# Second attention stage: wider VectorE and ScalarE operations, full-precision queries, and a new order of steps

### What does this kernel compute?

```python
# the expert layer before it: h = gelu(xt @ W1 + b1); y = sum_e gates[e] * (h @ W2[e] + b2[e])
lat = layernorm(latents, ln_l_w, ln_l_b)
ctx = layernorm(context, ln_c_w, ln_c_b)
q = (lat @ Wq); k, v = split(ctx @ Wkv)            # 16 heads of 64
attn = clip(q @ k.T * D ** -0.5, -11, 11)
attn = softmax(attn)
out = (attn @ v) @ Wo + bo
# after it: fp4 linear layers; the weights are quantized in blocks of 16 and turned on the chip
```

### What was edited?

The clip, the cast and the low half of the second attention now take both score tiles of an iteration in one operation of 128x1024 (in the last iteration still two of 128x512), and the low half is formed by VectorE alone. There are six exponential buffers for four. The query weights are used in float32 with a float32 normalized x, and are not split in halves; their load comes earlier. Two query tiles are projected ahead of the first scores, and each iteration's exponentials come ahead of the casts of the iteration before. A small exponential stands at the end of the experts. Several steps move: splits of weights and of the keys in the layers ahead of the experts, one value tile from ahead of the experts to behind them, the transposes of the fp4 weights to the last iterations, the products `m3` and `bias3` of the fourth attention behind `gateup2`, and the first half's addition of the projection ahead of the end of the second half's.

```diff
--- before.py
+++ after.py
@@ -46,8 +46,8 @@
 
 
 WEIGHTS = [("L0x", 4 * D), ("L0g", ER + E), ("L0b", D), ("lora", D), ("L1g", E), ("L2k", INNER), ("L2v", INNER)]
-WEIGHTS += [("L3k", D), ("L3v", D), ("L2q", INNER), ("L3q", D), ("L3r", E), ("L3gate", N3), ("L3up", N3), ("L2o", INNER), ("L3d", N3)]
-WHOLE = ("L2o", "L3d")
+WEIGHTS += [("L3k", D), ("L3v", D), ("L3q", D), ("L3r", E), ("L3gate", N3), ("L3up", N3), ("L2q", INNER), ("L2o", INNER), ("L3d", N3)]
+WHOLE = ("L2q", "L2o", "L3d")
...
@@ -88,8 +88,8 @@
 
 LOADS = [("L0x", "L1g"), ("L2k", "L2k"), ("L2v", "L2v")]
 EARLY_LOADS = len(LOADS)
-LOADS += [("L3k", "L3r"), ("L3gate", "L3up"), ("L2o", "L3d")]
-WHOLE_LOAD = len(LOADS) - 1
+LOADS += [("L2q", "L2q"), ("L3k", "L3r"), ("L3gate", "L3up"), ("L2o", "L3d")]
+QUERY_LOAD, WHOLE_LOAD = EARLY_LOADS, len(LOADS) - 1
 
...
@@ -106,12 +106,12 @@
 
 
 
-WHOLE_TURNS = ("f1", "a3")
+WHOLE_TURNS = ("f1", "a2", "a3")
 
 HU = 2
 NU = E * M1 // HU
 NH = 6
-NS = 4
+NS = 6
 NPR = 6
 NR = 3
 NC = NJ // 2
...
@@ -147,34 +144,37 @@
     o += [("norm", "c")] + both("leaky") + both("square0") + [("piece", 0), ("piece_low", 0), ("exp_scale", 0)]
     o += [("gates_x", 0), ("bias", 0)] + both("exp0") + both("mix0") + [("bias_low", 0), ("gates_bias", 0), ("norm_end", "c")]
     o += [("gate_tanh", 0), ("rec", 0), ("piece", 1), ("piece", 2), ("piece", 3)] + both("weigh0") + [("piece_low", 1), ("piece_low", 2)]
-    o += both("turn_w0") + [("turn_c", 0)] + both("gates0") + [("turn_c_low", 0), ("piece_low", 3), ("k", 0)]
-
-    o += both("combine0") + [("norm", "f0"), ("piece", 4), ("k_low", 0), ("norm_end", "f0"), ("piece_low", 4)] + turn("f0")
-    o += [("logits0", 0), ("base_x", 0), ("piece", 5), ("piece_low", 5), ("route", "0"), ("lora_scale", 0)] + both("lora") + both("base0")
-
-    o += [("k", 1)] + both("add_base0") + [("norm", "a1"), ("k_low", 1), ("k", 2), ("norm_end", "a1")]
-    o += [("norm", "f1"), ("k_low", 2), ("k", 3), ("norm_end", "f1"), ("v", 0), ("v", 1)] + turn("f1")
-    o += [("k_low", 3), ("v_low", 0), ("logits1", 0), ("v_low", 1), ("route", "1"), ("h", 0), ("h", 1), ("h", 2)]
-
-
-    fill = [pieces(6 + 2 * e, min(8 + 2 * e, len(PIECES))) for e in range(E)]
+    o += both("turn_w0") + both("gates0") + [("turn_c", 0), ("piece_low", 3)]
+
+    o += both("combine0") + [("norm", "f0"), ("piece", 4), ("norm_end", "f0"), ("piece_low", 4)] + turn("f0")
+    o += [("turn_c_low", 0), ("logits0", 0), ("base_x", 0), ("route", "0"), ("piece", 5), ("lora_scale", 0)] + both("lora") + both("base0")
+
+    o += [("k", 0), ("k", 1)] + both("add_base0") + [("norm", "a1"), ("k", 2), ("norm_end", "a1")]
+    o += [("norm", "f1"), ("k_low", 0), ("k", 3), ("norm_end", "f1"), ("v", 0)] + turn("f1")
+    o += [("k_low", 1), ("k_low", 2), ("logits1", 0), ("route", "1"), ("h", 0), ("h", 1), ("h", 2), ("k_low", 3), ("v_low", 0), ("piece_low", 5)]
+
+
+    fill = [range(6 + 2 * e, min(8 + 2 * e, len(PIECES))) for e in range(E)]
+    early = (2, 2, 2, 2, 3, 3, 3, 0)
     for e in range(E):
-        o += [("h", u) for u in (2 * e + 3, 2 * e + 4) if u < NU] + [("o", e)] + fill[e] + weight_ops(2)
-        o += ([("add_o", e - 1)] if e else []) + weight_ops(2)
-
-    o += [("v", 2), ("v", 3), ("k3", 0), ("v3", 0), ("add_o", E - 1)]
-
-    o += [("norm", "a2"), ("v_low", 2), ("norm_end", "a2"), ("v_low", 3)] + turn("a2") + [("k3_low", 0), ("bq", 0)]
-    o += [("q", 0), ("s", 0), ("e", 0), ("q", 1)]
+        o += [("h", u) for u in (2 * e + 3, 2 * e + 4) if u < NU] + [("o", e)] + [("piece", i) for i in fill[e]] + weight_ops(early[e])
+        o += [("piece_low", i) for i in fill[e]] + ([("add_o", e - 1)] if e else []) + weight_ops(early[e] and 2)
+
+    o += [("exp_table", 0), ("v", 1), ("v", 2), ("v", 3), ("k3", 0), ("v3", 0), ("add_o", E - 1)]
+
+    o += [("norm", "a2"), ("v_low", 1), ("norm_end", "a2"), ("v_low", 2)] + turn("a2") + [("v_low", 3)] + [("k3_low", 0), ("bq", 0)]
+    o += [("q", 0), ("q", 1), ("s", 0), ("e", 0), ("q", 2)]
     for n in range(NI + 3):
-        o += [("q", n + 2)] * (n + 2 < NC) + [("p", n)] * (n < NI) + [("s", n + 1), ("e", n + 1)] * (n + 1 < NI)
-        o += [("av", n - 1), ("heads", n - 1)] * (0 <= n - 1 < NI) + [("turn_o", n - 2)] * (0 <= n - 2 < NI) + [("proj", n - 3)] * (0 <= n - 3 < NI)
-        o += [("turn_w", n - 3)] * (3 <= n < 6) + [("m3", 0), ("bias3", 0)] * (n == 6)
-
-    o += [("add_proj", 0), ("stats", ("f2", 0)), ("quant_x", (0, 0, 1)), ("add_proj", 1), ("stats", ("f2", 1)), ("quant_x", (1, 0, 1))]
+        o += [("s", n + 1), ("e", n + 1)] * (n + 1 < NI) + [("p", n)] * (n < NI) + [("q", n + 3)] * (n + 3 < NC)
+        o += [("turn_w", 0)] * (n == NI)
+        o += [("av", n - 1), ("heads", n - 1)] * (0 <= n - 1 < NI) + [("turn_w", 1)] * (n == NI)
+        o += [("turn_o", n - 2)] * (0 <= n - 2 < NI) + [("proj", n - 3)] * (0 <= n - 3 < NI)
+        o += [("add_proj", 0), ("stats", ("f2", 0)), ("quant_x", (0, 0, 1))] * (n == NI)
+
+    o += [("turn_w", 2), ("add_proj", 1), ("stats", ("f2", 1)), ("quant_x", (1, 0, 1))]
     o += [("quant_x", (j, i, i + 1)) for i in (1, 2) for j in range(TT)] + [("norm", ("f2", j)) for j in range(TT)]
     o += [("quant_x", (j, i, i + 1)) for i in range(3, QX_OPS - 2) for j in range(TT)] + [("quant_x", (j, QX_OPS - 2, QX_OPS)) for j in range(TT)]
-    o += both("abs_x") + turn("f2") + [("gateup2", 0), ("quant_h", (0, 0, 1)), ("gateup2", 1), ("quant_h", (1, 0, 1))]
+    o += both("abs_x") + turn("f2") + [("gateup2", 0), ("quant_h", (0, 0, 1)), ("gateup2", 1), ("quant_h", (1, 0, 1)), ("m3", 0), ("bias3", 0)]
     o += [("quant_h", (j, i, i + 1)) for i in range(1, QH_OPS - 2) for j in range(TT)] + [("quant_h", (j, QH_OPS - 2, QH_OPS)) for j in range(TT)]
     o += both("abs_h") + both("gate2") + both("turn_h") + both("down2") + [s for j in range(TT) for s in (("add_down2", j), ("stats", ("a3", j)), ("center", ("a3", j)), ("norm", ("a3", j)))]
 
...
@@ -396,12 +396,13 @@
         OF, OTF = area([2, T], F32), area([NR, T], F32)
         RC = area([2, 2 * TT], F32)
         FMAX, FSCALE = area([TT, I2P // FB], F32), area([TT, I2P // FB], F32)
-        AT3 = area([TT, N3], F32)
+        AT3 = STAGE[:, AT["L2k"][0]:AT["L2k"][0] + TT * N3].rearrange("p (a b) -> p a b", a=TT)
         Q2H, Q2L = (HF[:, 2 * i:2 * i + 2, :].rearrange("p a b -> p (a b)").bitcast(F16).rearrange("p (a b) -> p a b", a=NC) for i in range(2))
         S3, P3 = (HF[:, 4 + i, :].rearrange("p (a b) -> p a b", a=TT) for i in range(2))
         FH, FM, FHT = (sb(n, [P, TT, I2P], F32) for n in ("fp4_hidden", "fp4_hidden_tanh", "fp4_hidden_turned"))
         P3T = sb("p3_turned", [P, TT, T], F32)
         AF, A3F = sb("hidden3", [P, TT, N3], F32), sb("hidden3_turned", [P, TT, N3], F32)
+        SPARE = sb("spare", [P, TT], F32)
         STEP = sb("fp4_step", [P, TT, I2P], BF16)
         QMAG = sb("fp4_weight_step", [P, NQ], F32)
 
...
@@ -444,6 +445,13 @@
             return GATE[:, 4 * ffn + layer:4 * ffn + layer + 1]
 
         col = lambda t, n: t[:, n * P:(n + 1) * P]
+
+        def p_parts(k):
+
+            return [(2 * k, 2)] if k < NI - 1 else [(2 * k, 1), (2 * k + 1, 1)]
+
+        def some(t, u, n):
+            return t[:, u, :] if n == 1 else t[:, u:u + n, :]
 
        ...
@@ -528,10 +536,6 @@
                     pool.wait_ge(EV["ctx_one_high"], 1)
                     g.tensor_tensor(C1L[:, :, 0:D], CTX[:, :].rearrange("p (t d) -> p t d", d=D), C1H[:, :, 0:D], ALU.subtract)\
                         .then_inc(EV["ctx_one_low"], 1)
-                if step == "p":
-                    u = 2 * k
-                    pool.wait_ge(EV["p_high"], u + 1)
-                    g.tensor_tensor(PL[:, u % NPR, :], EF[:, u % NS, :], PH[:, u % NPR, :], ALU.subtract).then_inc(EV["p_low_pool"], 1)
 
...
@@ -574,11 +578,7 @@
                 if step == "turn":
                     n, j = k
                     if n == "a2":
-
-                        b = until_filled(act, "turn", k)
-                        a.activation(col(QTF, j), b[:, 0:P], ACT.Identity, bias=vec("ln_l_b"), scale=vec("ln_l_w"))
-                        a.activation(col(QTH, j), b[:, 0:P], ACT.Identity, bias=vec("ln_l_b"), scale=vec("ln_l_w"))\
-                            .then_inc(EV["qT_high"], 1)
+                        high(("turn", k), col(QTF, j), "qT_whole", bias=vec("ln_l_b"), scale=vec("ln_l_w"))
                     elif n in WHOLE_TURNS:
                         high(("turn", k), col(QTF, j), "qT_whole")
...
@@ -636,19 +636,23 @@
                     z.then_inc(EV["gelu"], 1)
                 if step == "q":
                     high(("q", k), Q2H[:, k, :], "q_high", n=2 * T, scale=SCALE2)
+                if step == "exp_table":
+
+                    act.wait_ge(EV["constants"], 2)
+                    a.activation(SPARE[:, :], MHALF[:, :], ACT.Exp)
                 if step == "e":
                     for u in (2 * k, 2 * k + 1):
                         if u >= NS:
```

(46 more changed lines are left out.)

### What did one profiled run look like?

The page is one execution under the profiler, slowest core; times in us unless marked ns, Lnnn a source line. Parts: engine busy times, 40 slices in busy tenths (PEclk is TensorE's granted clock), DMA queues, the critical chain, the costliest instruction groups (busy, mean ns, idle before and its releaser), DMA issues.

```text
span 145.1 us, 2615 instructions; the slowest of 8 cores (144.2 to 145.1 us)
## 1 busy us (share of the span) xinstructions
PE 103.4 (71%) x912; PEld 79.2 (55%) x912; DVE 101.9 (70%) x337; ACT 74.6 (51%) x176; POOL 22.2 (15%) x46
## 2 busy tenths in 40 slices
PE   0156754597999999997297689997257077768973
PEld 0134423264899999994175568876122065354562
DVE  1657898699439595658428889978767966665770
ACT  3469452144996644415769889993022220414440
POOL 7340001011000000001003453351210002003000
PEclk9999999999999999999959999999965555555699
DMA  3799999991000000000000000000000000000001
GB/s 97 142 298 281 318 327 309 353 320 80 0 0 0 5 0 0 0 0 2 5 0 0 5 0 5 0 5 0 2 0 0 0 0 5 2 0 0 0 0 36
DMA packets 3136, 9.42 MB, mean 65 GB/s; under 512 B 484, under 2 KB 1124, under 8 KB 3124
## 3 DMA queue, kind: packets, MB, share of 16 engines
q1 hardware_dynamic: 3124, 9.26, 21.1%
HBM read 9.13 MB, written 0.13 MB: 64 GB/s over the span
## 4 chain that ended last, share of the span: by engine, by line
PE 42%; DVE 27%; ACT 18%; issue 7%; DMA 2%; POOL 2%; SPq 0%; ACTq 0%; DVEq 0%
PE bank L1272 10%; PE bank L1264 10%; PE bank L1157 5%; ACT experts L651 5%; PE bank L1143 3%; PE bank L1145 3%; PE bank L1144 3%; DVE experts L1034 3%; ACT experts L644 3%; DMA ctx_turned<-ctx_turned_dram 2%; DVE stats L730 2%; PE bank L1410 2%; POOL rstd L522 1%; PE bank L1375 1%; DVE weights_lo L876 1%
## 5 line engine op out<-in xcount | busy, mean ns | idle before, releaser
L634 ACT ACTIVATE hidden<-bank,vectors 128x256 f32<-128x256 f32 x32 | 13.0, 479 | 8.6 <-PE bank L1264 8.4
L1157 PE MATMUL bank<-identity,normed 128*128 128x128 f32 x14 | 5.1, 422 | 16.7 <-DVE normed L863 10.4
L1272 PE MATMUL bank<-experts,hidden 128*128 128x128 f32 x128 | 16.4, 279 | 0.0
L1272 PEld LDWEIGHTS bank<-experts,hidden 128*128 128x128 f32 x128 | 16.0, 192 | 0.5
L1264 PE MATMUL bank<-qT_affine,experts 128*128 128x256 f32 x64 | 15.4, 386 | 0.0
L1157 PEld LDWEIGHTS bank<-identity,normed 128*128 128x128 f32 x14 | 2.4, 169 | 19.5 <-issue 5.9
L534 POOL TENSOR_TENSOR experts<-experts 128x512 f16<-128x512 f32 x8 | 9.3, 1162 | 21.3 <-ACT experts L651 21.3
L1264 PEld LDWEIGHTS bank<-qT_affine,experts 128*128 128x128 f32 x64 | 11.6, 190 | 1.4
L876 DVE TENSOR_TENSOR weights_lo<-weights_stage,weights_hi 128x512 f16<-128x512 f32 (+3 forms) x12 | 7.4, 641 | 6.6 <-ACT weights_hi L554 6.6
L522 POOL TENSOR_TENSOR rstd<-var_eps,minus_half 128x2 f32<-128x2 f32 x5 | 3.5, 701 | 53.9 <-DVE var_eps L838 33.4
L1034 DVE TENSOR_TENSOR experts<-experts 128x512 f16<-128x512 f32 x8 | 9.9, 1232 | 2.1 <-ACT experts L651 2.1
(11 more groups left out here) (279 smaller groups left out, 291.0 us busy)
## 6 DMA issues: line engine op xcount, KB each, us to landing
experts<-experts_dram SPq DMA_DIRECT2D x8, 512.0 KB, 13.5
weights_stage<-weights_dram SPq DMA_DIRECT2D x2, 512.0 KB, 7.2
weights_stage<-weights_dram SPq DMA_DIRECT2D x1, 832.0 KB, 21.8
weights_stage<-weights_dram SPq DMA_DIRECT2D x1, 708.0 KB, 20.3
weights_stage<-weights_dram SPq DMA_DIRECT2D x1, 640.0 KB, 21.4
fp_weight_rows<-fp_rows_dram SPq DMA_DIRECT2D x1, 576.0 KB, 18.0
weights_stage<-weights_dram SPq DMA_DIRECT2D x1, 424.0 KB, 6.2
bias_rows<-bias_rows_dram SPq DMA_DIRECT2D x1, 131.2 KB
```

Source lines behind the costliest of these rows:

```text
L634: z = a.activation(HF[:, k % NH, i * T:(i + 1) * T], b[:, i * T:(i + 1) * T], ACT.Gelu, bias=VEC[:, m:m + 1], scale=1.0)
L1157: i = nc.tensor.transpose(b[0:rows, n * P:(n + 1) * P], src, IDENT[:, :])
L1272: mm(col(b, j), HF[:, u, h:h + P], w2(k, m), start=m == 0, stop=False)
```

### What were the times without the change?

| What | Value |
|---|---|
| time, median of 3 runs | 147.37 us (147.13 to 154.44) |
| profiled execution, own time / span of the slowest core | 147.29 us / 145.1 us |
| busy over the span | PE 103.4 us, DVE 101.9 us, ACT 74.6 us, POOL 22.2 us |
| 46 to 60 us (experts), 14.0 us long | PE busy 14.00, DVE 10.19, ACT 7.53 |
| 84 to 88 us (second attention), 4.0 us long | PE 3.32, DVE 3.59, ACT 3.56, POOL 1.44 |
| 88 to 108 us, 20.0 us long | PE 14.26, DVE 16.83, ACT 11.77, POOL 6.03 |
| exponential of 128x512 (L644, ACT), 16 times | 590 ns each |
| GpSimd's low half of 128x512 (L534), 8 times | 1162 ns each |
| division of 128x256 (L1040) and its reciprocal (L1038), DVE, 8 times | 425 ns and 171 ns each |
| copy of the turned output 128x256 (L545, ACT), 8 times | 384 ns each |
| four affine copies of the turned x on ACT (L579, L580), two per tile | from 68.60 to 70.12 us |
| table load ahead of the first exponential (L644, ACT) | 1283 ns, between 72 and 74 us |

### What happened to the run time?

Change in run time: -1.2%.

The changed kernel takes 145.43 us (median; 145.2 in the shortest run), the kernel before 147.25 us in the same series. The ratio is 0.988, with a 95% interval of 0.9857 to 0.9903: faster, by 1.8 us, and less than 2%. The forecast was 141.6 us. Each kernel ran four times, and one of its runs was slow (154.44 us before, 153.23 after); the ratio is that of the other three.

A forecast was written before the change was run, and what follows sets the result against it. It took the second attention, no engine full, as bound by a ring of waits, the experts by TensorE. Gains of 2.1 + 1.5 + 1.5 + 0.6 + 0.4 = 6.1 us, less 0.3 for gaps, gave 141.6 us, between 138.4 and 145.0.

The forecast's parts named there:

- gaps: Whole kernel: 0.3 us added to the summed forecast for gaps between the engines, from 141.3 to 141.6 us.
- the one ahead of the experts: Ahead of the experts: weight split and key halves off VectorE's path, 1.5 us, and a value tile moved away, 0.6 us.
- the overlap of the attention's engines: Second attention: 2.1 us from overlapping VectorE and ScalarE and a narrower last low half, up to 0.4 us from earlier addition.
- the sum of the busier engine's operations: Second attention: VectorE's sum 2.55 us, ScalarE's 2.6 us per iteration instead of 2.78; 8 iterations gain about 0.2 us each.
- the last, narrow iteration: End of the second attention: 0.5 us gained as the last low half is 128x512.
- the earlier addition: Second attention's projection: the first half's addition, moved earlier, brings up to 0.4 us.
- The price of the low half: Second attention: a 128x1024 low half on VectorE alone costs about 1.2 us, no more than VectorE pays now.
- weight splits and key halves: Ahead of the experts: a 0.69 us weight split and the key halves leave VectorE's chain, gaining 1.5 us with its cast.
- a value tile moved behind the experts: Front of the experts: a value tile of 0.6 us leaves it, gaining 0.6 us.
- One affine copy per tile and no low half of x: Start of the second attention: one 0.35 us affine copy per tile instead of two, no x low half, about 1.0 us.
- the second query tile: Start of the second attention: it fills the 1.46 us wait for the first query tile's halves, put at 0.5 us.
- the table load: Start of the second attention: it ran beside other waits, so moving it brings nothing.

### Why was the forecast wrong?

The direction was right, faster; the size was not: the forecast's terms came to 6.1 us, less 0.3 us for gaps, and 1.8 us were measured (147.25 to 145.43 us; 141.6 us was the forecast). By the median of the eight cores 0.3 us was won up to the end of the experts, 1.0 us from there to the first query product of the second attention and 1.6 us in the attention; 1.0 us was lost again behind it. The step that failed most is the one ahead of the experts, 2.1 us forecast and 0.3 measured: work taken off VectorE's path was counted as time won, and by the trace TensorE's queue took its place. The next is the overlap of the attention's engines, 2.5 us forecast and 1.6 measured: scores wait on TensorE behind the product with the values, which gave a period of 2.94 us for the 2.6 forecast.

**The attention's period: operations right, ring missed.** The forecast took the period of an iteration as the sum of the busier engine's operations, about 2.6 us for 2.78, since "the two engines overlap". The wide operations cost what was forecast (low half 1226 ns, clip 692, cast 1054). But the period became 2.94 us: scores stood on TensorE behind the product with the values, which waits for VectorE's low half, and ScalarE's exponentials waited 4.1 us in all for scores. That the order of the scores costs this is shown: with the scores moved two iterations ahead and nothing else changed the period fell to 2.42 us, ScalarE's wait to 0.8 us and the stretch from the first scores to the last addition of the projection went from 28.48 to 27.48 us in every core. A ring was left there too, of 4.85 us for two iterations, through the product, the transpose and ScalarE. That kernel took 143.49 us; the other 1.0 us of its gain over the changed kernel lay in the tail behind the attention (41.22 us for 42.26) and is not the ring's. With casts put ahead of exponentials, as before, the same wide operations form a ring of cast, low half and clip of 3.09 us; so exponentials first was worth 1.2 us, and wide operations without it would have been a step back in the steady iterations. The forecast's sum also left out the query tiles, 687 ns of VectorE and 603 ns of ScalarE for each.

**What the 1.6 us of the attention are.** Only half of them stand where the forecast put its gain. By the medians 0.8 us lies ahead of the first low half (5.7 us after the first scores before, 4.84 after), 1.05 us between the first iteration's low half and the last's, and the end is 0.3 us longer. The first part the forecast does not have, and at least 0.6 us of it goes with TensorE's clock: before, the granted clock had fallen to half on all eight cores at 70.3 to 72.2 us, and the first exponential came 1.47 us after the first scores; with the full clock of the changed kernel it came after 0.86 us. TensorE had little to do ahead of the fall, from about 67.4 to 70.5 us only 0.6 us of transposes in the slowest core; now its first query product comes 1.4 us sooner. That this kept the clock up is argued, not shown by a run. The other part comes from the steps at both ends, above all the last, narrow iteration (1.70 us for 2.83, less the 0.3 us of the longer end, where 0.5 us was forecast); the steady iterations, forecast at 0.2 us less each, are slower on average. What the earlier addition brought was not measured apart.

The Trainium skill, Perfetto Trace Analysis, section Optimizing Scalar/DVE Operations, says that grouping into larger operations helps if the engine is saturated, and that where the engines are not saturated but cause bubbles on others, breaking instructions up may let work be completed sooner. The trace agrees: VectorE was busy 23.41 of 29.7 us before in this stretch, 79%, so it was not saturated, and with the order of casts and exponentials of before the wide operations lengthened the ring of cast, low half and clip from 2.78 to 3.07 us.

**The price of the low half.** That VectorE alone does 128x1024 in the time of 128x512 beside GpSimd was right: 1226 against 1232 ns, and 684 ns for 128x512 with GpSimd idle. The Trainium skill, SBUF — State Buffer, section Who interferes with whom, says that a VectorE instruction with two inputs in SBUF contends with a GpSimd instruction that reads SBUF; these numbers agree.

**Ahead of the experts: the step that failed most.** The forecast counted 1.5 us for weight splits and key halves taken off VectorE's path and 0.6 us for a value tile moved behind the experts; the experts ended 0.3 us earlier. With the old order of this part put back alone the kernel took 145.05 us and the experts ended at 64.88 us, for 65.04. A split in the chain of waits is not worth its own length: the 0.69 us split had covered TensorE's product of the router, and with it gone the next operation started 0.25 us sooner and waited for that product. The first expert product comes between 0.3 us later and 1.9 us sooner, by core, 0.5 us in the medians, and the experts themselves, forecast unchanged, took 30.2 us for 30.0 on every core (30.0 again with the old order ahead of them); why is open. At the same time a key tile of 1.28 us moved from a gap of TensorE into its queue ahead of the experts; in the slowest core that queue alone is the chain from 28.68 to 34.13 us. How the two share the loss is argued from the trace, not shown: the run that put only the key tile back left a PSUM bank unread for 4.38 us and took 148.59 us.

**The start of the attention: 1.5 us forecast, 1.0 measured.** One affine copy per tile and no low half of x brought the 1.0 us forecast for them (end of the experts to first query product, 5.16 to 4.14 us). The 0.5 us for the second query tile did not come: first query product to first scores is 2.56 us for a median of 2.54. And that median mixes two clocks: the kernel before took 2.27 us on the four cores with a granted clock of 0.73 or more in this stretch and 2.8 to 2.9 us on the four at about half, so against the former the changed kernel, at full clock, is 0.3 us slower here. Its two float32 query tiles take 1.97 us, one float16 tile took 0.82 us with its six products, and the first scores stand behind both tiles. That the table load brings nothing was right: it had run while ScalarE waited for scores.

**The tail: not in the forecast at all.** Behind the attention the median core took 42.26 us for 41.22. Core by core the tail is between 40.3 and 42.7 us over the two kernels and goes with TensorE's granted clock in it: 40.3 us at 0.83, 42.6 us at 0.64 to 0.68. The runs do not show it to be a cost of the change, nor rule that out: five kernels with the very same tail had medians of 41.17, 41.21, 41.22, 41.85 and 42.55 us, and with the two moved products taken out of it it was 41.99 us, each from one profiled execution. It is as large as the effects sought, and it hid most of the 1.2 us that casts first cost. The slowest core, which the metric takes, had 42.6 us both times; its 1.5 us came ahead of the tail. What sets which core gets which clock stays open.

### What carries over to other kernels?

Before an operation's duration is counted as a gain, ask what ran under it: look at what the next operation would have waited for, on every engine that works in order. When a loop is spread over several engines, its period can be the longest ring of waits and not the sum of the busiest engine; wide operations make rings longer, and the remedy here was to issue the first stage (here the scores) far enough ahead that no later stage of an older iteration stands before it. Move a producer and the reader that frees its buffer together.

### What did the runs show of the hardware?

- TensorE's granted clock differs between cores that run the same instructions, and with it a stretch of 41 us by 2.4 us: at a mean of 0.83 it took 40.3 us, at 0.64 to 0.68 about 42.6 us.
- A float32 product of 128x128 with 256 columns took 0.49 us at the full granted clock, a float16 one 0.11 us (the query tiles, two products of the first kind or six of the second).
- The clock fell at the start of the attention in one kernel and not in the other: to half on all eight cores for 3.4 to 6.8 us before, on none after, and the same first scores took 1.46 and 0.85 us.
- GpSimd's help with the low halves saved VectorE nothing: of an iteration's two, one of 128x512 beside GpSimd took it 1232 ns, and both in one of 128x1024 alone 1226 ns (684 ns for 128x512 alone).
